# First attention of a vision tower: ScalarE's copies and factor ahead of the exponentials, and the Newton steps of a reciprocal root on VectorE in nine operations

## The diff under test

On ScalarE the copy of the outputs and the copies of the values come ahead of the first image's first exponential, and the second image's factor ahead of the second exponential. The Newton steps leave GpSimd's list and stand in VectorE's, between `reciprocals` and the second `products`, as three times three operations. On SyncE the store of the deviations moves behind the load of the first image's maxima, and their load back moves behind that of the reciprocals, directly ahead of the store of the second image's maxima.

```diff
             def _(sp):                     # SyncE, step
                     if s.has(1):
                         store_max(s, 0)
-                    if s.has(4):
-                        p = s.mod(4, 2)
-                        sp.wait_ge(sem("rs"), (i + 5) * NEWTON_OPS)
-                        ...
-                        sp.dma_start(std_dram[p, 0:N2].rearrange("(r c) -> r c", c=VC), rstd[:]).then_inc(sem("std_st"), 16)
                     ...                    # vc load, reciprocals' store
                         keys_max(s, 1, 0)
                     if s.has(4):
                         p = s.mod(4, 2)
-                        sp.wait_ge(sem("std_st"), 16 * (i + 5))
+                        sp.wait_ge(sem("rs"), (i + 5) * ROOT_OPS)
                         hold(sp, sem("pass"))
-                        after(sp, sem("xh"), i + 3)
-                        sp.dma_start(rsb[p][:], std_dram[p, 0:N2]...).then_inc(sem(f"rsb{p}"), 16)
+                        after(sp, sem(f"rsb{p}"), 16 * s.half(4))
+                        sp.dma_start(std_dram[p, 0:N2].rearrange("(r c) -> r c", c=VC), rstd[:]).then_inc(sem("std_st"), 16)
                     ...                    # reciprocals' loads (rbc)
+                    if s.has(4):
+                        p = s.mod(4, 2)
+                        sp.wait_ge(sem("std_st"), 16 * (i + 5))
+                        hold(sp, sem("pass"))
+                        after(sp, sem("xh"), i + 3)
+                        sp.dma_start(rsb[p][:], std_dram[p, 0:N2]...).then_inc(sem(f"rsb{p}"), 16)
                     if s.has(1):
                         store_max(s, 1)
             def _(act):                    # ScalarE, step
                     if s.has(5):
                         square(s)
+                    if s.has(-1):
+                        outputs(s, -1, 1)
+                    if s.has(1):
+                        v_copy(s)
                     if s.has(0):
                         exponentials(s, 0, 0, 0)
-                    if s.has(-1):
-                        outputs(s, -1, 1)
-                    if s.has(1):
-                        v_copy(s)
+                    if s.has(1):
+                        same(s, 1, 1)
                     if s.has(0):
                         exponentials(s, 0, 0, 1)
-                    if s.has(1):
-                        same(s, 1, 1)
             def _(dve):                    # VectorE
+                def newton(s):
+                    nth = s.i + 4
+                    dve.wait_ge(sem("seed"), 3 * nth + 3)
+                    k = 0
+                    for _ in range(3):
+                        nc.vector.tensor_tensor(nwt[:], rstd[:], rstd[:], ALU.mult).then_inc(sem("rs"), 1)
+                        dve.wait_ge(sem("rs"), nth * ROOT_OPS + k + 1)
+                        nc.vector.tensor_tensor(nwb[:], nwt[:], vneg[:], ALU.mult).then_inc(sem("rs"), 1)
+                        dve.wait_ge(sem("rs"), nth * ROOT_OPS + k + 2)
+                        nc.vector.scalar_tensor_tensor(rstd[:], nwb[:], 1.5, rstd[:], ALU.add, ALU.mult).then_inc(
+                            sem("rs"), 1)
+                        k += 3
+                        dve.wait_ge(sem("rs"), nth * ROOT_OPS + k)
                     if s.has(-1):          # step
                         reciprocals(s)
+                    if s.has(4):
+                        newton(s)
                     if s.has(1):
                         products(s, 1)
                         row_max(s, 1)
             def _(pool):                   # GpSimd
-                def newton(s):             # 3 x 4 tensor_tensor operations
-                    ...
                     if s.has(0):
                         for x in range(2):
                             less_max(s, 0, x)
-                    if s.has(4):
-                        newton(s)
                     if s.has(0):
                         for x in range(2):
                             less_max(s, 1, x)
```

More of the change, by code:

```diff
@@ L450, in lsh_attention @@
         vrow = n.sb("vrow", [1, N2])
-        vc, vneg, rstd, nwt, half3 = (n.sb(x, [N2 // VC, VC]) for x in ("vc", "vneg", "rstd", "nwt", "half3"))
+        vc, vneg, rstd, nwt, nwb = (n.sb(x, [N2 // VC, VC]) for x in ("vc", "vneg", "rstd", "nwt", "nwb"))
         eps = n.sb("eps", [128, 1])
+        ROOT_OPS = 9
         nbits = n.sb("nbits", [N2 // VC, VC], I32)
@@ L495, in _ @@
                     nc.vector.memset(b[:], 0.0).then_inc(sem("cleared"), 1)
-                nc.vector.memset(half3[:], 1.5)
                 nc.vector.memset(eps[:], EPS_LN)
@@ L549, in step @@
                         store_max(s, 0)
-                    if s.has(4):
-                        p = s.mod(4, 2)
-                        sp.wait_ge(sem("rs"), (i + 5) * NEWTON_OPS)
-                        hold(sp, sem("pass"))
-                        after(sp, sem(f"rsb{p}"), 16 * s.half(4))
-                        sp.dma_start(std_dram[p, 0:N2].rearrange("(r c) -> r c", c=VC), rstd[:]).then_inc(sem("std_st"), 16)
                     if s.has(5):
@@ L570, in step @@
                         p = s.mod(4, 2)
-                        sp.wait_ge(sem("std_st"), 16 * (i + 5))
+                        sp.wait_ge(sem("rs"), (i + 5) * ROOT_OPS)
                         hold(sp, sem("pass"))
-                        after(sp, sem("xh"), i + 3)
-                        sp.dma_start(rsb[p][:], std_dram[p, 0:N2].rearrange("(o c) -> o c", o=1).broadcast_to(
-                            [128, N2])).then_inc(sem(f"rsb{p}"), 16)
+                        after(sp, sem(f"rsb{p}"), 16 * s.half(4))
+                        sp.dma_start(std_dram[p, 0:N2].rearrange("(r c) -> r c", c=VC), rstd[:]).then_inc(sem("std_st"), 16)
                     if s.has(-1):
@@ L584, in step @@
                                     sem(f"rbc{p}"), 16)
+                    if s.has(4):
[3 more added lines that the diff above has]
+                        after(sp, sem("xh"), i + 3)
+                        sp.dma_start(rsb[p][:], std_dram[p, 0:N2].rearrange("(o c) -> o c", o=1).broadcast_to(
+                            [128, N2])).then_inc(sem(f"rsb{p}"), 16)
                     if s.has(1):
@@ L785, in step @@
                         square(s)
-                    if s.has(0):
-                        exponentials(s, 0, 0, 0)
                     if s.has(-1):
@@ L792, in step @@
                     if s.has(0):
-                        exponentials(s, 0, 0, 1)
+                        exponentials(s, 0, 0, 0)
                     if s.has(1):
                         same(s, 1, 1)
+                    if s.has(0):
+                        exponentials(s, 0, 0, 1)
                     if s.has(5):
@@ L862, in guess @@
                     dve.wait_ge(sem("vc"), 16 * (nth + 1))
-                    after(dve, sem("rs"), nth * NEWTON_OPS)
+                    after(dve, sem("rs"), nth * ROOT_OPS)
                     after(dve, sem("std_st"), 16 * nth)
@@ L917, in less_max @@
                         nc.gpsimd.tensor_tensor(v, v, nmb[im][:, :, j, :], ALU.add).then_inc(sem("sub"), 1)
-                def newton(s):
[L920 to L928, removed]
                 def residual(s):
```

## The computation

```python
def _layernorm(x, axis=-1, eps=1e-05):
    m = jnp.mean(x, axis=axis, keepdims=True)
    v = jnp.var(x, axis=axis, keepdims=True)
    return (x - m) / jnp.sqrt(v + eps)

def _L0_attn_ref(x, Wq, bq, Wv, bv, hyperplanes):
    q = (x @ Wq + bq).reshape(b_, s_, H, D)
    v = (x @ Wv + bv).reshape(b_, s_, H, D)
    qa = jnp.concatenate([q, jnp.ones((b_, s_, H, 1), q.dtype)], axis=-1)
    bits = (jnp.einsum('bshe,ey->bshy', qa, hyperplanes) >= 0).astype(jnp.int32)
    buckets = jnp.einsum('bshy,y->bsh', bits, 2 ** jnp.arange(NH, dtype=jnp.int32))
    ...
    scores = jnp.einsum('bhid,bhjd->bhij', qh, qh) / math.sqrt(E)
    same = (bkt[:, :, :, None] == bkt[:, :, None, :]).astype(scores.dtype)
    att = jax.nn.softmax(scores * (C - 2.0 + same), axis=-1)
    out = jnp.einsum('bhij,bhjd->bhid', att, vh)

h = h + _L0_attn_ref(_layernorm(h, axis=-1), ...)   # 128 images, 169 tokens each, E = 128, H = 8, D = 16
```

## Where the time went without the edit

| | |
|---|---|
| median of 3 runs | 3156.43 us (3152.1 to 3158.54) |
| profiled execution, own time | 3149.75 us |
| its span | 3147.9 us |
| busy share of the span | PE 84%, VectorE 64%, ScalarE 51%, GpSimd 54% |
| busy in 750 us of the first attention (600 to 1350) | PE 614.42, VectorE 538.25, ScalarE 472.11, GpSimd 540.80 us |
| granted TensorE clock there | 0.96 of full speed |

### Its profile

One profiled execution on the slowest core, in us unless ns is written; L12 is line 12 of the kernel. 1 busy time (PEld: TensorE's weight loads), 2 busy tenths in 40 slices (PEclk: granted clock), 3 DMA queues, 4 the chain that ended last, 5 costly groups with the idle time before them and its releaser, 6 DMA issues. The chain is left out here.

```text
span 3147.9 us, 91697 instructions
## 1 busy us (share of the span) xinstructions
PE 2659.8 (84%) x33498; PEld 1755.8 (56%) x33499; DVE 2007.9 (64%) x3894; ACT 1614.4 (51%) x2625; POOL 1712.8 (54%) x2925
## 2 busy tenths in 40 slices
PE   3996788887888888775999999999999992888887
PEld 2443454444454445442566666666666661777776
DVE  8895777777677767762456666666666663455554
ACT  3553666666666666651555555555555540444443
POOL 3883777676777777762244444444444455333333
PEclk8997999999999999995999999999999995999999
DMA  6321454445554544450111111111211111555554
GB/s 258 113 91 30 142 150 145 150 145 149 145 149 146 159 136 149 145 156 24 28 50 56 57 56 57 56 57 56 91 56 58 56 55 59 175 178 180 176 181 140
DMA packets 218013, 351.29 MB, mean 112 GB/s; under 512 B 65456, under 2 KB 122928, under 8 KB 216496
## 3 DMA queue, kind: packets, MB, share of 16 engines
q1 hardware_dynamic: 200256, 296.83, 31.5%
q0 software_dynamic: 15232, 37.98, 3.3%
q10 hardware_dynamic: 2160, 11.45, 0.9%
HBM read 299.40 MB, written 46.57 MB: 110 GB/s over the span
## 5 line engine op out<-in xcount | busy, mean ns | idle before, releaser
L917 POOL TENSOR_TENSOR lsh_scr<-lsh_scr,lsh_nmb 128x507 f32<-128x507 f32 x512 | 583.8, 1174 | 271.4 <-DMA lsh_nmb<-maxima 267.6
L1439 DVE TENSOR_REDUCE att_nmx<-att_s 128x6 f32<-128x1014 f32 x256 | 310.7, 1214 | 270.4 <-PE att_s L1176 270.2
L736 ACT ACTIVATE lsh_scr<-lsh_scr 128x1014 f32<-128x1014 f32 x256 | 267.9, 1047 | 361.3 <-POOL lsh_scr L917 360.1
L1345 ACT ACTIVATE att_prob<-att_s 128x1014 f32<-128x1014 f32 x256 | 260.2, 1017 | 191.7 <-PE att_s L1176 190.5
L1614 POOL DMA_INDIRECT t_sorted<-att_rows,att_dest x192 | 189.2, 986 | 289.0 <-DVE att_dest L1542 243.3
L1771 POOL DMA_INDIRECT out<-moe_ys,moe_ids x176 | 170.2, 967 | 295.7 <-DVE moe_ys L1871 290.9
L818 DVE SCALAR_TENSOR_TENSOR lsh_scr<-lsh_fac,lsh_s 128x2028 f32<-128x2028 bf16 x128 | 288.2, 2252 | 66.7 <-PE lsh_s L603 66.4
L826 DVE TENSOR_REDUCE lsh_nm<-lsh_scr 128x12 f32<-128x2028 f32 x128 | 290.3, 2268 | 4.4
L752 ACT ACTIVATE lsh_fac<-lsh_s,lsh_col 128x2028 bf16<-128x2028 f32 x128 | 249.8, 1951 | 57.4 <-PE lsh_s L603 55.8
L1808 PE MATMUL moe_y<-hT,moe_hid 128*128 x1408 | 202.5, 287 | 36.4 <-issue 32.4
L229 PE MATMUL tok_pst<-tok_xg,tok_w 128*128 128x384 f32 (+1 forms) x520 | 192.0, 525 | 42.1 <-DMA tok_w<-in_wtok 29.5
(11 more groups left out here) (259 smaller groups left out, 6452.9 us busy)
## 6 DMA issues: line engine op xcount, KB each, us to landing
lsh_nmb<-maxima SPq DMA_DIRECT2D x128, 676.0 KB, 4.3
moe_w<-in_w SPq DMA_DIRECT2D x176, 256.0 KB
lsh_nmb<-maxima SPq DMA_DIRECT2D x256, 169.0 KB, 4.7
moe_xs<-t_sorted SPq DMA_DIRECT2D x176, 129.0 KB
att_rb<-reciprocals SPq DMA_DIRECT2D x64, 338.0 KB
tok_blk<-in_xblk SPq DMA_DIRECT2D x14, 896.0 KB, 4.6
hT<-in_ximg ACTq DMA_DIRECT2D x8, 1352.0 KB, 17.3
tok_pat<-in_xpatch SPq DMA_DIRECT2D x13, 832.0 KB, 6.2
```

Of the source, the lines that this page charges most:

```text
L736: fn(p[:, 2 * x:2 * x + 2, :], p[:, 2 * x:2 * x + 2, :], ACT.Exp, scale=scale).then_inc(sem("exp"), 1)
L917: nc.gpsimd.tensor_tensor(v, v, nmb[im][:, :, j, :], ALU.add).then_inc(sem("sub"), 1)
L1345: fn(prob[im][:, j:j + 2, :], ps_s[:, j:j + 2, 0:3 * T], ACT.Exp, scale=scale).then_inc(sem("exp"), 1)
L1439: nc.vector.tensor_reduce(nmx[im][:, :, 32 * j + D:32 * j + D + 33:32].rearrange("p x j -> p j x"), ps_s[:, j:j + 2, 0:3 * T].rearrange("p ...
```

## A guess before measuring

A loop through SyncE's queue, 16.99 us a step, was taken to bound the kernel, not a busy engine. Growth of 1.4 to 2.5 us a step, likeliest 125 us over 64 steps, gave 3280 us, range 3205 to 3325.

## Timing with the edit

The changed kernel takes 3374.71 us (median of 4 runs, 3367.6 to 3387.03) against 3155.24 us before: 219 us slower, a ratio of 1.07 with a 95% interval of 1.0666 to 1.0734. The span of the profiled execution is 3385.2 us. From the first to the last of 54 reciprocals a step takes 21.18 us on average, against 17.44 before (1122.3 and 924.1 us over 53 steps).

The account below looks back on a forecast made before the run.

Parts of the forecast that it names:

- the price of the nine Newton operations on VectorE: Between reciprocals and products, on the loop: nine operations at 0.16 us each add at least 1.44 us a step.
- the lower end of a step's growth: Nine Newton operations on VectorE: a step grows by 1.4 us, 90 us over 64 steps.
- the upper end, 2.5: SyncE's new order: a second loop of 19.5 us, 2.5 more than now; 160 us over 64 steps.
- the loop: First attention, through SyncE's queue: stores and loads of maxima and denominators, then reciprocals to next store; 16.99 us a step.
- The second loop on SyncE: Deviations' store behind first image's load of maxima, their load before second image's store: 19.5 us, 2.5 more than now.
- The sum had put 4.09 us from that store to its load: Second loop's sum: 4.09 + 1.64 + 3.67 + 0.33 us, twice; 4.09 runs from maxima's store to their load.
- ScalarE's order: Earlier copies and factor on ScalarE ready scores and output copies earlier; denominators' store gains little, being off the loop.

## Review

### Why it came out slower than predicted

- **The main cause** of the 219 us is that the nine Newton operations, which VectorE now does between the reciprocals and the second products, take 4.41 us a step there. Most of that is waiting for GpSimd, since nine times 0.16 would be 1.44. With them alone back on GpSimd the kernel took 3199.96 us, 175 less than the changed kernel's 3374.71; with them left on VectorE but with one input of each operation in PSUM it took 3232.41 us, 142 less, although there were twelve operations then. Their mean fell from about 490 ns (455 to 519) to about 160 (157 to 165), with GpSimd at work beside them.
- **What they wait for.** Every operation of the nine reads two inputs from SBUF, or one tensor twice, while GpSimd subtracts the maxima from SBUF in operations of 1.18 us each. In the trace a Newton operation ends when GpSimd's running one does (to within 0.04 us in the step shown), and the next one, which depends on it, meets GpSimd's following operation: 1.14 and then 1.06 us for what takes 0.16 alone. VectorE's operations with one input in PSUM, beside the same GpSimd work, do not stretch in this trace: centring takes 496 to 499 ns in all 54 cases and the division 507 to 509, while the normalisation, of the same size but with both inputs in SBUF, reaches 1311. This is what the Trainium skill states under SBUF — State Buffer, "Who interferes with whom": an instruction of VectorE with two SBUF inputs contends with one of GpSimd that reads SBUF, and the later one blocks fully. These runs agree, in both the stretch and its end with PSUM inputs.
- **The step of the prediction that failed** is the price of the nine Newton operations on VectorE, "at 0.16 us each they add at least 1.44 us a step". It made the lower end of a step's growth; the upper end, 2.5, came from SyncE's new order. The place in the loop was right, and so was the direction; the operations took 4.41 us, three times as much, and the step grew by 3.74. The 0.16 was read from an operation with a single tensor input that ran while GpSimd was idle. It could have been seen before: when the Newton steps were still GpSimd's, one of them went from 0.20 to 0.48 us beside VectorE's normalisation, which reads two tensors from SBUF (timeline of the kernel before):

```profile
1000.91 0.20 POOL L926 TENSOR_TENSOR lsh_nwt<-lsh_nwt,lsh_vneg 26x13 f32<-26x13 f32 x1
1001.10 0.49 DVE L857 TENSOR_TENSOR lsh_xh<-lsh_cent,lsh_rsb 128x338 f32<-128x338 f32 x1
1001.19 0.48 POOL L926 TENSOR_TENSOR lsh_nwt<-lsh_nwt,lsh_half 26x13 f32<-26x13 f32 x1
```

- **The sum on VectorE's list closes.** Per step, over 54 steps of each kernel: Newton 4.41 and gaps between its operations 0.28; first guesses 0.39 more (they are stretched too, 47.6 against 26.4 us); less idle time before the reciprocals 0.57, the row copies 0.42, the products 0.24 and the division 0.06. That makes 3.79 us; the step grew by 3.74. Over 64 steps it is 239 us, and the profiled spans differ by 237.3. The 0.42 of the row copies hides two changes (averages over 420 to 1380 us): the first image's copy waited 1.50 us before and now 0.03, the second image's waited 0.29 and now 1.43.
- **Part of the loss comes by way of TensorE's clock.** Its granted clock fell from 0.96 to 0.84 of full speed in the 750 us from 600 on. In the step shown it was 1.00 up to 1004.7; then TensorE sat idle for 4.48 us, before the second bucket pass, until the late products were done; from 1009.1 to 1012.5 it was 0.50, the lower of its two levels (1.2 GHz). The two pairs of projections that follow took 1.49 and 1.33 us there, 2.86 us a step on average against 1.69 before, and the second image's copy waits for the turned maxima that come behind them. If all of that copy's longer wait (1.43 against 0.29) is the clock's, this is an estimate of 1.1 us of a step's 3.74. It goes with the Newton operations: with them on GpSimd the copy waits 0.34 us, and with one input in PSUM 0.74.

```profile
1009.19 0.47 PE L599 MATMUL lsh_s<-lsh_bits 32*128 32x169 bf16 x8 [4.48 <-DVE lsh_scr L818]
...
1009.89 1.49 PE L653 MATMUL lsh_g<-lsh_xh,lsh_wq 128*128 128x338 f32 x2
...
1011.17 1.33 PE L656 MATMUL lsh_g<-lsh_xh,lsh_wq 128*128 128x338 f32 x2
...
1013.26 0.33 DVE L835 COPY lsh_nmT<-lsh_o 64x169 f32<-64x169 f32 x1 [1.50 <-PE lsh_o L645]
```

- **The second loop on SyncE** was predicted as the upper bound, 2.5 us a step: the deviations' store behind the load of maxima, and their load ahead of the second image's store. The mechanism exists, but it is neither that large nor what bounds the changed kernel. With the Newton steps on GpSimd this order costs 47.5 us (3199.96 against 3152.44 with the new order of ScalarE only), 0.74 us a step. Two things come late there, and no run separates them: the second image's store of maxima, 1.53 us after its copy, and VectorE's first guesses, which wait for the deviations' store and then run beside GpSimd (1.15 us idle and 1.81 busy a step, against 0 and 0.47). In the changed kernel the second image's maxima are stored within 0.5 us of their copy in all 46 steps from 420 to 1380 us, so SyncE is waiting for VectorE there. The sum had put 4.09 us from that store to its load; in the changed kernel it was 1.90, with no load issued in the 4 us ahead of the store. That this is the reason was not tried.
- **ScalarE's order** was judged to lie off the loop, and does: alone it gave 3152.44 us, a ratio of 1.0015 to the kernel before.
- **What stays open.** The Newton steps on VectorE under the old order of SyncE were not tried, so the 175 us hold for the new order. The granted clock is 0.92 with the Newton steps on GpSimd and 0.93 with PSUM inputs, so part of the 175 and of the 142 us will have come back through the clock; no run separates it from VectorE's shorter operations. The changed kernel was not run again beside the experiments, and the kernel before took 7 us less there (3148.39 against 3155.24), so the two differences are uncertain by about that much.

### What to carry to other kernels

A small operation's price is that of the place where it will run: before work is moved from GpSimd to VectorE, see what GpSimd does at that time, and whether the operation reads two tensors from SBUF. A chain of dependent operations pays for each link, up to one whole GpSimd operation every time (1.1 us here), so nine links of 0.16 cost 4.4 us. One input in PSUM avoids it, even at the price of extra copies (12 operations in 1.91 us), and the same work left on an engine with slack cost less still here (3199.96 against 3232.41 us).

### What was not expected of the hardware

- The contention is nearly one-sided in this kernel: GpSimd's subtraction takes 1178 ns on average in the changed kernel and 1174 before (single ones up to 1772 against 1226), while VectorE's operations grow from 160 to up to 1137 ns.
- Operations with a single input are not all safe. The first guesses (one SBUF input and an output in SBUF) reach 1168 ns, while a copy with one SBUF input and its output in PSUM stays at 157 on average. The Trainium skill's SBUF — State Buffer, "Who interferes with whom", says that a tensor-with-scalar operation can enter a mode that takes both ports, and contends then; the rows agree.
- From the second image's store of maxima to the load that waits for it, one step of the kernel before took 4.09 us, where loads of other tensors had been issued 1 to 4 us ahead of the store, and one of the changed kernel 1.90, where none had been issued for 4 us. The averages are 3.98 and 1.92.
